# Five single moves beside the attention levels: residual input tiles, logits, last selector, last values' scaling, squares taken per selector

## The chip, the cores and the metric

The kernel runs on one core of a Trainium2 chip. The metric is the device time of one execution in microseconds (us), from the first instruction to the last. The engines are TensorE (PE in the rows; PEld is its weight load), VectorE (DVE), ScalarE (ACT), GpSimd (POOL) and SyncE (SP).

## The reference

Two residual blocks follow each other. With `ln` a plain layer norm:

```python
x = x + ln(attention(ln(x)))          # x: 8 x 1024 x 128
x = x + ln(moe(ln(x)))

# attention: 8 heads of 64, a gated linear recurrence over time
q, k, v = heads(xn @ Wq), heads(xn @ Wk), heads(xn @ Wv)
alpha = sigmoid(heads(xn @ Wa + ba))
k = k / max(norm(k), 1e-12)
S = a_t * S + k_t v_t^T               # a scan over 1024 steps
o_t = S^T q_t
out = o @ Wo + residual

# moe: top 2 of 8 experts (softmax gate), swiglu with 176 units, plus one shared swiglu mlp
```

## The kernel before

The 8192 tokens are worked in 16 groups `g` of 512 (4 tiles of 128). The first half of the program is attention, the second the experts; only attention is touched here.

Attention replaces the scan by a binary tree over positions: for each half `c` of the heads (two pairs of heads) there are seven levels `l`, for runs of 1, 2, 4, ... 64 positions. In a level, TensorE multiplies keys with queries (`level`, L669 for level 0, L672 for 1, L676 for 2 to 4, L679 for 5 and 6), VectorE then multiplies queries and keys by the products of the gates (`update`, L916) and, in the first five levels, puts the scores into place with masked copies (`merge`, L930 and L939). From level 5 on, ScalarE copies scores (`spread` L799, `place` L790). One group is thus 14 steps, (c, l) = (0, 0) to (1, 6), and level l + 1 waits for level l's update.

All other work of TensorE is laid beside these levels by a table written by hand, `BESIDE`: for each step a list of items (kind, group offset, number). The kinds are k, q, a, v (projections of keys, queries, gates and values by `split3`, three matmuls of 512 columns, L290 to L292), s (the squared norms of the keys: "selector" matmuls of 2 columns, L635), w (scores times values, L698), f (states times queries, L713), o (output projection, L298), kv (products for the states, L642), r (keys turned back to tokens, L650), x and t (transposes, L627), l (the router's logits of group g - 2, L631).

Those items that need a bank of PSUM take the two banks `PJ[0]` and `PJ[1]` in turn, in the order in which they stand in the table. So an item waits until the item two places ahead of it has been read out (`bank_free`, L592): by VectorE for s (`key_squares`, L945, counted by `n_read`), v (`scale_values`, L956, `v_scaled`) and kv (`states`, L973, `s_step`), by ScalarE for the rest (`take`, counted by `act_evac`; L757 and L758 for k, L763 for q, L769 for a, L777 for l, L779 for r). w, f and o use other banks.

ScalarE goes through its copies in one fixed order: in each step first `spread` and `place`, then the takes of that step's items, then what else the step has: in (1, 4) the normalised attention output `OSUM` (L429), in (1, 5) the residual input tiles `X1` of the coming group (L429). GpSimd makes gate products (L866), the q products of level 0 (`one_run`, L853), the norms' roots (L872) and the layer norms' roots (L420 to L424). The waits are semaphores; each engine works in program order.

Of the kernel before, what the change touches and what calls it, by code (L numbers as in the profile page):

```python
# [21 lines left out]
ALU = mybir.AluOpType  # L22
# [6 lines left out]
NT = 4  # L29
GT = NT * P  # L30
NG = B * SEQ // GT
# [13 lines left out]
LN_EPS, NORM_EPS = 1e-5, 1e-12  # L45
# [181 lines left out]
def build(nc, x, Wq, Wk, Wv, Wa, ba, Wo, gamma, beta, gate_w, w_gate, w_up, w_down, sw_gate, sw_up, sw_down,  # L227
# [4 lines left out]
    with top:  # L232
        def sbuf(ctx, name, shape, dt=F32):
            return ctx.enter_context(nc.sbuf_tensor(name, shape, dt))
# [68 lines left out]
        def add_residual(v, s, bank, slot, n):  # L303
            v.wait_ge(s.wo_done, n)
            nc.vector.tensor_tensor(OSUM[:, :, :], bank[:, :].rearrange("p (t d) -> p t d", d=D), X1[:, slot, :, :], ALU.add).then_inc(s.wo_read, 1)
            v.wait_ge(s.wo_read, n)

        def by_tile(w, i):
            return w[:, i, 0:EF].rearrange("p (t u) -> p t u", u=P)
# [62 lines left out]
        with att:  # L372
# [8 lines left out]
            N2 = sbuf(att, "N2", [P, 2, NT, 4])  # L381
# [15 lines left out]
            PJ = [att.enter_context(nc.psum_tensor(f"PJ{i}", [P, GT], F32)) for i in range(2)]  # L397
# [28 lines left out]
            def apply(row, src, dst):  # L426

                for t in range(NT):
                    last = nc.scalar.activation(dst(t), src(t), ACT.Identity, scale=RSA[:, row, t:t + 1], bias=NBA[:, row, t:t + 1])  # L429
                return last  # L430
# [46 lines left out]
            with nc.Block() as block:  # L477
                s = A[0]
# [57 lines left out]
                def _(v):  # L536
# [23 lines left out]
            STEPS = [(g, c, l) for g in range(NG) for c in range(2) for l in range(NL)]  # L560
            LEADING = [(kind, 0, n) for kind, n in (("k", 0), ("a", 0), ("k", 1), ("q", 0), ("s", 0), ("q", 1), ("s", 1), ("a", 1), ("a", 2), ("a", 3))]
# [5 lines left out]
            at_item = {it: i for i, it in enumerate(items)}  # L567

            nth_made, nth_taken, made, taken = {}, {}, 0, 0
# [17 lines left out]
            with nc.Block() as block:  # L587
                s = A[1]
# [153 lines left out]
                def _(act):  # L742
# [60 lines left out]
                    def fed_tiles(g):  # L803

                        act.wait_ge(s.x2_root, g + 1)
                        apply(PLAIN[FED], tile_of(g), lambda t: XH2[:, t, :]).then_inc(s.xh2_ready, 1)
# [3 lines left out]
                    for g, c, l in STEPS:  # L810
                        if l == BLOCKS:
                            spread(g, c)
                        if l >= BLOCKS:
                            place(g, c, l)
                        for it in plan[g, c, l]:
                            take(it)
                        if (c, l) == (0, 2):
                            act.wait_ge(s.in_root, g + 1)
                            apply(PLAIN[COMING] if g == NG - 1 else TWICE, tile_of(g + 1), lambda t: XHAT[:, t, :]).then_inc(s.xhat_ready, 1)
                        elif (c, l) == (0, 3) and g >= 2:  # L820
                            fed_tiles(g - 2)
                        elif (c, l) == (1, 4) and g:
                            act.wait_ge(s.out_root, g)
                            apply(PLAIN[ATTENDED], lambda t: OSUM[:, t, :], lambda t: OSUM[:, t, :]).then_inc(s.normed, 1)
                        elif (c, l) == (1, 5) and g < NG - 1:
                            if g:
                                act.wait_ge(s.wo_read, g)
                            apply(PLAIN[COMING], tile_of(g + 1), lambda t: X1[:, (g + 1) % 2, t, :]).then_inc(s.x1_ready, 1)
                        if (g, c, l) == (NG - 2, 1, 0):
                            act.wait_ge(s.exp_in, 1)  # L830
                            nc.scalar.activation(LG[:, OPENING, :], LG[:, OPENING, :], ACT.Exp).then_inc(s.exp_done, 1)
                        if g == NG - 1 and c and l in (2, 3):
                            act.wait_ge(load_ffn, 8 * 16)
                            nc.scalar.activation(by_tile(GUH, l - 2), by_unit(GUR, l - 2), ACT.Copy)
                            nc.scalar.activation(GUH[:, l - 2, EF:], GUR[:, l - 2, EF:], ACT.Copy)
# [67 lines left out]
                def _(v):  # L903
# [34 lines left out]
                            mask = MASK[:, MASK_AT[l]:MASK_AT[l] + 2 * NT * m].unsqueeze(1).unsqueeze(3).broadcast_to([P, 2, 2 * NT * m, sz])  # L938
                            nc.vector.copy_predicated(out, mask, got).then_inc(s.merged, 1)  # L939

                    def key_squares(g, c):

                        for n in (2 * c, 2 * c + 1):
                            v.wait_ge(s.proj_done, nth_made["s", g, n])
                            nc.vector.tensor_scalar(N2[:, c, :, 2 * (n % 2):2 * (n % 2) + 2], PJ[at_item["s", g, n] % 2][:, 0:NT * 2].rearrange("p (t h) -> p t h", h=2),  # L945
                                                    NORM_EPS ** 2, None, ALU.max).then_inc(s.n_read, 1)

                    def scale_values(g, t):

                        if t == 0:  # L950
                            v.wait_ge(s.rn_ready, half(g, 1) + 1)
                            if g:
                                v.wait_ge(s.kv_done, half(g - 1, 1) + 1)
                        v.wait_ge(s.proj_done, nth_made["v", g, t])
                        by_head = lambda ap: ap.rearrange("p (a h d) -> p a h d", a=2, d=DH)
                        nc.vector.tensor_tensor(by_head(V[:, t, :]), by_head(PJ[at_item["v", g, t] % 2][:, :]),  # L956
                                                RN[:, :, t, :].unsqueeze(3).broadcast_to([P, 2, 4, DH]), ALU.mult).then_inc(s.v_scaled, 1)
# [18 lines left out]
                    OPENING_PARTS = [(NG - 2, 1, 5), (NG - 1, 0, 2), (NG - 1, 0, 4), (NG - 1, 0, 5), (NG - 1, 1, 3)]  # L976
                    opening = Routing(LG[:, 0:NT, :], W8, [r[:, :, :] for r in R1], CH, CHT)
                    key_squares(0, 0)
                    v.wait_ge(load_rest, 16)
                    statistics(link, COMING, tile_of(1), s.in_stat)  # L980
                    for g, c, l in STEPS:
                        for i in range(2):
                            update(g, c, l, i)
                        if (c, l) == (1, 0) and g:
                            add_residual(v, s, OB[0], (g - 1) % 2, g)
                        if l < BLOCKS:
                            merge(g, c, l)
                        if (c, l) == (0, 0) and g >= 2:
                            v.wait_ge(s.x_new, g - 1)
                            statistics(link, FED, tile_of(g - 2), s.x2_stat)  # L990
                        elif (c, l) == (0, 1) and g:
                            states(g - 1, 1)
                        elif (c, l) == (0, 3):
                            key_squares(g, 1)
                        elif (c, l) == (0, 5):
                            scale_values(g, 0)
                        elif (c, l) == (0, 6):
                            scale_values(g, 1)
                            scale_values(g, 2)
                        elif (c, l) == (1, 0):  # L1000
                            scale_values(g, 3)
                        elif (c, l) == (1, 1):
                            states(g, 0)
                        elif (c, l) == (1, 2) and g:
                            statistics(link, ATTENDED, lambda t: OSUM[:, t, :], s.out_stat)
                        elif (c, l) == (1, 4) and g < NG - 1:
                            key_squares(g + 1, 0)
                        elif (c, l) == (1, 6) and g < NG - 1:
                            v.wait_ge(s.in_root, g + 1)
                            statistics(link, COMING, tile_of(g + 2), s.in_stat)  # L1010
                        if (g, c, l) == (NG - 2, 0, 5):
                            centre(link, OPENING, s.exp_in)
                        elif (g, c, l) in OPENING_PARTS:
                            v.wait_ge(s.exp_done, 1)
                            v.wait_ge(load_ffn, 8 * 16)
                            route(link, OPENING_PARTS.index((g, c, l)), opening, s.routed)
# [8 lines left out]
        with moe:  # L1025
# [83 lines left out]
            with nc.Block() as block:  # L1109
                s = M[0]  # L1110
# [282 lines left out]
            with nc.Block() as block:  # L1393
                s = M[1]
# [69 lines left out]
```

## Time and profile before

| | |
|---|---|
| median of 3 runs | 1453.72 us (1453.23 to 1461.25) |
| the profiled execution | 1452.99 us, its span 1451.2 us |
| TensorE busy | 1322.1 us, 91% of the span |
| VectorE, GpSimd, ScalarE busy | 1010.3, 852.5, 824.5 us |
| mean granted TensorE clock | 0.956 of full speed (2.4 GHz) |

The span starts at the first instruction. Groups 0 to 15 of attention take it from 43.5 us to about 880 us, some 51.3 us a group; the experts take the rest. A busy share says how much an engine did, not what the others waited for; for that one looks at single steps.

### The profile page before, as it was taken

Reading aid. Unit: us, or ns where it says so; the run is one execution under the profiler, and the core shown is the slowest. Engines: PE = TensorE matmul, PEld = TensorE weight load, DVE = VectorE, ACT = ScalarE, POOL = GpSimd, SP = SyncE. Lnnn points to the kernel's source line nnn. Section 1 sums busy time; section 2 is a strip of 40 time slices with the busy share of each in tenths; the row PEclk is TensorE's granted clock in tenths of the full one; section 3 lists DMA queues with packets and bytes.
Section 4 is the critical chain, followed back from the end, with each engine's and each line's share of the span. In section 5 each row is a group of like instructions: output and inputs, shape, how many; then the busy total and the mean of one; then the engine's idle time right before and its main releaser. Section 6 shows DMA issues by size and latency. Waiting matters only on the chain. (4 is left out here: it accounts for less than half of the span.)

```text
span 1451.2 us, 49271 instructions
## 1 busy us (share of the span) xinstructions
PE 1322.1 (91%) x20656; PEld 1053.2 (73%) x20656; DVE 1010.3 (70%) x2161; ACT 824.5 (57%) x1512; POOL 852.5 (59%) x934
## 2 busy tenths in 40 slices
PE   1799999999999999999999887699999999999997
PEld 0578777877877777787787775467777777777775
DVE  0687787778778777776877886875565656565564
ACT  2455565565565557556556654365566666665564
POOL 2643674574475467456546625466666767676665
PEclk9898999989999999999999987899999999999998
DMA  8000000000000000000000000000000000000000
GB/s 228 7 4 3 3 3 3 3 3 3 4 3 3 3 3 4 3 4 3 3 3 3 3 3 1 1 8 8 9 8 8 7 7 7 7 7 14 7 8 15
DMA packets 17688, 15.56 MB, mean 11 GB/s; under 512 B 2785, under 2 KB 14929, under 8 KB 17489
## 3 DMA queue, kind: packets, MB, share of 16 engines
q1 hardware_dynamic: 17488, 12.65, 3.1%
q8 instruction: 156, 2.56, 0.8%
q14 instruction: 44, 0.35, 0.1%
HBM read 8.45 MB, written 4.19 MB: 9 GB/s over the span
## 5 line engine op out<-in xcount | busy, mean ns | idle before, releaser
L1307 POOL TENSOR_TENSOR HGL<-HG,HGH 128x512 fp32r<-128x512 f32 x224 | 289.6, 1297 | 175.3 <-ACT HGH L1252 172.9
L916 DVE TENSOR_TENSOR Z<-Z,TT 128x512 f32<-128x512 f32 x384 | 272.4, 750 | 89.9 <-PE L L679 79.5
L1343 DVE TENSOR_TENSOR TU<-SG,U 128x512 f32<-128x512 f32 x176 | 119.9, 681 | 146.0 <-PE U L292 80.2
L1259 ACT ACTIVATE SG<-G 128x512 f32<-128x512 f32 x224 | 133.1, 594 | 115.8 <-PE G L292 115.8
L1252 ACT ACTIVATE HGH<-HG 128x512 fp32r<-128x512 f32 x224 | 140.8, 629 | 61.2 <-DVE HG L1347 56.6
L757 ACT ACTIVATE Z<-PJ 128x512 f32<-128x512 f32 x64 | 38.4, 600 | 185.4 <-PE PJ L292 185.4
L853 POOL TENSOR_TENSOR Z<-Z,AL 128x512 f32<-128x512 f32 x64 | 87.9, 1383 | 64.1 <-ACT Z L763 36.4
L1347 DVE TENSOR_TENSOR HG<-TU,C 128x512 f32<-128x512 f32 x176 | 120.9, 687 | 6.1
L290 PE MATMUL PJ<-XH,WL 128*128 128x512 f32 x192 | 100.5, 523 | 26.7 <-PEq L477 17.0
L676 PEld LDWEIGHTS L<-Z 64*64 64x64 f32 x6144 | 102.3, 138 | 22.9 <-DVE Z L916 19.7
L676 PE MATMUL L<-Z 64*64 64x32 f32 x6144 | 113.4, 223 | 2.5 <-DVE Z L916 2.3
L421 POOL TENSOR_SCALAR VAR<-MVA 128x4 f32<-128x4 f32 x47 | 22.9, 487 | 155.8 <-DVE MVA L409 153.5
L939 DVE COPY_PREDICATED AC<-MASK,L 128x512 f32<-128x512 uint32 x128 | 109.9, 858 | 1.1
L290 PE MATMUL G<-XH,GUL 128*128 128x512 f32 x224 | 95.5, 427 | 7.7 <-PEq L1177 4.0
L1206 PE MATMUL Y<-HGH,WDL 128*128 128x512 f32 x224 | 94.0, 420 | 8.2 <-POOL HGL L1307 7.7
L290 PE MATMUL U<-XH,GUL 128*128 128x512 f32 x224 | 91.1, 407 | 9.7 <-DVE TU L1343 9.6
L872 POOL TENSOR_TENSOR RN<-N,HALF 128x16 f32<-128x16 f32 x32 | 94.8, 2961 | 2.5 <-DVE N L945 2.5
L866 POOL TENSOR_TENSOR TT<-TT 128x256 f32<-128x256 f32 (+2 forms) x192 | 86.0, 448 | 15.1
L291 PE MATMUL U<-XL,GUH 128*128 128x512 f32 x224 | 89.8, 401 | 0.0
L291 PE MATMUL G<-XL,GUH 128*128 128x512 f32 x224 | 89.3, 399 | 0.0
L292 PE MATMUL U<-XH,GUH 128*128 128x512 f32 x224 | 89.0, 397 | 0.0
L292 PE MATMUL G<-XH,GUH 128*128 128x512 f32 x224 | 89.0, 397 | 0.0
(187 smaller groups left out, 3240.6 us busy)
## 6 DMA issues: line engine op xcount, KB each, us to landing
out<-X SPq DMA_DIRECT2D x16, 256.0 KB, 2.3
GUR<-in_L_ffn_w_gate SPq DMA_DIRECT2D x1, 704.0 KB, 17.7
GUR<-in_L_ffn_w_up SPq DMA_DIRECT2D x1, 704.0 KB, 6.7
WD<-in_L_ffn_w_down SPq DMA_DIRECT2D x1, 704.0 KB, 6.3
X<-in_L_attn_x SPq DMA_DIRECT2D x1, 256.0 KB, 3.1
Z<-in_L_attn_Wq SPq DMA_DIRECT2D x1, 256.0 KB, 3.3
Z<-in_L_attn_Wk SPq DMA_DIRECT2D x1, 256.0 KB, 3.9
Z<-in_L_attn_Wv SPq DMA_DIRECT2D x1, 256.0 KB, 4.2
```

What stands on the lines that cost most here:

```text
L290: nc.tensor.matmul(out, wl, xh, start=True, stop=False)
L291: nc.tensor.matmul(out, wh, xl, start=False, stop=False)
L292: return nc.tensor.matmul(out, wh, xh, start=False, stop=True)
L676: last = nc.tensor.matmul(out, keys(p, h, cols), seconds, start=True, stop=True)
L872: nc.gpsimd.tensor_tensor(RN[:, c, :, :].rearrange("p t h -> p (t h)"), N2[:, c, :, :].rearrange("p t h -> p (t h)"), HALF[:, 0:NT * 4], A ...
L916: nc.vector.tensor_tensor(z, z, run, ALU.mult).then_inc(s.up, 1)
L939: nc.vector.copy_predicated(out, mask, got).then_inc(s.merged, 1)
L1252: nc.scalar.activation(HGH[0:rows, n % RING, :], HG[0:rows, n % RING, :], ACT.Copy).then_inc(s.hgh_done, 1)
L1259: nc.scalar.activation(SG[0:rows, n % 2, :], G[n % 2][0:rows, :], ACT.Silu).then_inc(s.silu_done, 1)
L1307: nc.gpsimd.tensor_tensor(HGL[0:rows, n % RING, :], HG[0:rows, n % RING, :], HGH[0:rows, n % RING, :].bitcast(F32), ALU.subtract).then_inc ...
L1343: nc.vector.tensor_tensor(TU[:, n % 2, :], SG[:, n % 2, :], U[n % 2][:, :], ALU.mult).then_inc(s.tu_done, 1)
L1347: nc.vector.tensor_tensor(HG[:, n % RING, :], TU[:, n % 2, :], C[j][:, :], ALU.mult).then_inc(s.hg_done, 1)
```

## The change

Five entries are moved.

- `X1`, the residual input tiles of the next group, is made by ScalarE in step (1, 1) in place of (1, 5).
- l, the logits, goes from (0, 5) to (1, 2), between k and a.
- s of the next group's second pair ("last selector") goes from (1, 4) to (1, 5), between q and a.
- `scale_values(g, 3)` is done ahead of `merge` in (1, 0), where it stood behind it.
- `key_squares` takes one selector at a time: in (0, 3) the first is read ahead of `merge` and the second behind it, and for the next group one is read in (1, 4) and one in (1, 5).

```diff
-                      (0, 5): [("o", -1, 0), ("l", -2, 0), ("v", 0, 1)],
+                      (0, 5): [("o", -1, 0), ("v", 0, 1)],
...
-                      (1, 2): [("k", 1, 0), ("a", 1, 0)],
+                      (1, 2): [("k", 1, 0), ("l", -2, 0), ("a", 1, 0)],
                       (1, 3): [("f", 0, 0), ("k", 1, 1)],
-                      (1, 4): [("s", 1, 0), ("q", 1, 0), ("s", 1, 1)],
-                      (1, 5): [("q", 1, 1), ("a", 1, 1)],
+                      (1, 4): [("s", 1, 0), ("q", 1, 0)],
+                      (1, 5): [("q", 1, 1), ("s", 1, 1), ("a", 1, 1)],
...
-                        elif (c, l) == (1, 5) and g < NG - 1:
+                        elif (c, l) == (1, 1) and g < NG - 1:
                             if g:
                                 act.wait_ge(s.wo_read, g)
                             apply(PLAIN[COMING], tile_of(g + 1), lambda t: X1[:, (g + 1) % 2, t, :]).then_inc(s.x1_ready, 1)
...
-                    def key_squares(g, c):
-
-                        for n in (2 * c, 2 * c + 1):
-                            v.wait_ge(s.proj_done, nth_made["s", g, n])
...
+                    def key_squares(g, n):
+
+                        at = 2 * (n % 2)
+                        v.wait_ge(s.proj_done, nth_made["s", g, n])
...
+                        if (c, l) == (1, 0):
+                            scale_values(g, 3)
+                        elif (c, l) == (0, 3):
+                            key_squares(g, 2)
                         if l < BLOCKS:
                             merge(g, c, l)
...
                         elif (c, l) == (0, 3):
-                            key_squares(g, 1)
+                            key_squares(g, 3)
...
-                        elif (c, l) == (1, 0):
-                            scale_values(g, 3)
...
-                        elif (c, l) == (1, 4) and g < NG - 1:
-                            key_squares(g + 1, 0)
+                        elif (c, l) in ((1, 4), (1, 5)) and g < NG - 1:
+                            key_squares(g + 1, l - 4)
```

Below, each fence is a stretch of one engine's program; the waits in brackets are the semaphores of that row, "PJ<-XH,WL" is the first matmul of a projection and "PJ<-SELH,KSQ" a selector.

TensorE in (1, 4) and (1, 5), before, from the last selector on: s, then level 5, then q and a.

```order
439 L635 MATMUL PJ<-SELH,KSQ 128x2 [waits a1_act_evac,a1_n_read]
440 L635 MATMUL PJ<-SELH,KSQ 128x2 x3
441 L679 MATMUL L<-Z 32x32 [waits a1_merged,a1_up]
442 L679 MATMUL L<-Z 32x32 x15
443 L679 MATMUL L<-Z 32x32 [waits a1_merged,a1_up]
444 L679 MATMUL L<-Z 32x32 x15
445 L290 MATMUL PJ<-XH,WL 128x512 [waits a1_xl_ready,a1_act_evac]
446 L291 MATMUL PJ<-XL,WH 128x512
447 L292 MATMUL PJ<-XH,WH 128x512
448 L290 MATMUL PJ<-XH,WL 128x512 [waits a1_xl_ready,a1_n_read]
449 L291 MATMUL PJ<-XL,WH 128x512
450 L292 MATMUL PJ<-XH,WH 128x512
```

The same place, changed:

```order
439 L679 MATMUL L<-Z 32x32 [waits a1_merged,a1_up]
440 L679 MATMUL L<-Z 32x32 x15
441 L679 MATMUL L<-Z 32x32 [waits a1_merged,a1_up]
442 L679 MATMUL L<-Z 32x32 x15
443 L290 MATMUL PJ<-XH,WL 128x512 [waits a1_xl_ready,a1_n_read]
444 L291 MATMUL PJ<-XL,WH 128x512
445 L292 MATMUL PJ<-XH,WH 128x512
446 L635 MATMUL PJ<-SELH,KSQ 128x2 [waits a1_act_evac]
447 L635 MATMUL PJ<-SELH,KSQ 128x2 x3
448 L290 MATMUL PJ<-XH,WL 128x512 [waits a1_xl_ready,a1_act_evac]
449 L291 MATMUL PJ<-XL,WH 128x512
450 L292 MATMUL PJ<-XH,WH 128x512
```

The selector went behind q. As the banks go in turn, a (row 448) now waits for `act_evac`, ScalarE's copy of that q, where it waited for `n_read`, VectorE's read of the selector.

ScalarE in (1, 5) and (1, 6), before: spread, place, q (L763), a (L769), the residual tiles (L429), place.

```order
253 L799 ACTIVATE AT<-AC 64x16x64
254 L790 ACTIVATE AT<-L 32x16x32 [waits a1_spread,a1_lv_done]
255 L790 ACTIVATE AT<-L 32x16x32
256 L763 ACTIVATE Z<-PJ 128x128x2x2 [waits a1_lv_done,a1_q_one,a1_proj_done]
257 L769 ACTIVATE AL<-PJ,BA 128x512 [waits a1_up,a1_t_ready,a1_q_one,a1_proj_done]
258 L429 ACTIVATE X<-X,NBA,RSA 128x128 [waits a1_wo_read]
259 L429 ACTIVATE X<-X,NBA,RSA 128x128 x3
260 L790 ACTIVATE AT<-L 64x16x64 [waits a1_lv_done]
```

The same place, changed:

```order
254 L799 ACTIVATE AT<-AC 64x16x64 [waits a1_merged,a1_within_done]
255 L799 ACTIVATE AT<-AC 64x16x64
256 L790 ACTIVATE AT<-L 32x16x32 [waits a1_spread,a1_lv_done]
257 L790 ACTIVATE AT<-L 32x16x32
258 L763 ACTIVATE Z<-PJ 128x128x2x2 [waits a1_lv_done,a1_q_one,a1_proj_done]
259 L769 ACTIVATE AL<-PJ,BA 128x512 [waits a1_up,a1_t_ready,a1_q_one,a1_proj_done]
260 L790 ACTIVATE AT<-L 64x16x64 [waits a1_lv_done]
```

Four copies (L429) left the place between a and the last place; q's copy still stands behind spread and place.

TensorE in (0, 5), before: the output projection, the logits (L631), the values (L290 with the operands changed round).

```order
521 L298 MATMUL OB<-WO,OT 128x128 [waits a1_ot_ready]
522 L298 MATMUL OB<-WO,OT 128x128 x7
523 L631 MATMUL PJ<-GW,XT 128x8 [waits a1_act_evac,a1_v_scaled]
524 L631 MATMUL PJ<-GW,XT 128x8 x3
525 L290 MATMUL PJ<-WH,XL 128x512 [waits a1_act_evac]
```

The same place, changed:

```order
521 L298 MATMUL OB<-WO,OT 128x128 [waits a1_ot_ready]
522 L298 MATMUL OB<-WO,OT 128x128 x7
523 L290 MATMUL PJ<-WH,XL 128x512 [waits a1_v_scaled]
524 L291 MATMUL PJ<-WL,XH 128x512
525 L292 MATMUL PJ<-WH,XH 128x512
```

The wait for VectorE's read of the values ahead (`v_scaled`) passed from the logits to the values; the logits now stand in (1, 2) and wait there for `s_step`, as a did.

## Rows read from the trace of the kernel before

**Rows 1.** TensorE in time, group 8 from (1, 4) on: start, length, work, [idle<-releaser]

```profile
496.90 1.27 PE L676 MATMUL L<-Z 64*64 64x32 f32 x64
...
503.49 0.63 PE L290 MATMUL PJ<-XH,WL 128*128 128x512 f32 x1
...
506.09 0.50 PE L290 MATMUL PJ<-XH,WL 128*128 128x512 f32 x1 [0.31 <-ACT Z L763]
...
507.69 1.14 PE L669 MATMUL L<-Z 64*64 64x32 f32 x64
509.82 1.23 PE L650 MATMUL PJ<-ident,Z 128*128 128x128 f32 x8 [0.99 <-ACT AL L769]
...
512.00 1.17 PE L672 MATMUL L<-Z 64*64 64x64 f32 x64
```

**Rows 2.** ScalarE in time, the same stretch of group 8

```profile
500.00 0.60 ACT L763 ACTIVATE Z<-PJ 128x512 f32<-128x512 f32 x1 [1.83 <-PE PJ L292]
500.49 1.64 ACT L429 ACTIVATE OSUM<-OSUM,NBA,RSA 128x128 f32<-128x128 f32 x4
502.03 2.11 ACT L799 ACTIVATE AT<-AC 64x1024 f32<-64x1024 f32 x2
504.23 1.19 ACT L790 ACTIVATE AT<-L 32x512 f32<-32x512 f32 x2
505.44 0.60 ACT L763 ACTIVATE Z<-PJ 128x512 f32<-128x512 f32 x1
...
506.65 1.64 ACT L429 ACTIVATE X<-X,NBA,RSA 128x128 f32<-128x128 f32 x4
```

**Rows 3.** TensorE: (1, 4) of group 4; (0, 0), (0, 1), (0, 3) of 5; (0, 3) of 9

```profile
289.06 1.27 PE L676 MATMUL L<-Z 64*64 64x32 f32 x64
...
300.94 1.14 PE L669 MATMUL L<-Z 64*64 64x32 f32 x64
...
304.18 1.17 PE L672 MATMUL L<-Z 64*64 64x64 f32 x64
...
312.19 1.14 PE L676 MATMUL L<-Z 64*64 64x32 f32 x64
...
519.00 1.14 PE L676 MATMUL L<-Z 64*64 64x32 f32 x64
```

**Rows 4.** Stretches of time: busy time of each engine (instructions), granted clock, DMA

```profile
293.20:299.90 6.70, 6.70 (x106) 5.41 (x107) 3.72 (x5) 6.54 (x12) 4.29 (x3) 0.53 0.01 2
316.60:319.90 3.30, 3.30 (x63) 2.78 (x57) 2.01 (x3) 1.69 (x4) 3.06 (x5) 0.50 0.02 5
500.90:504.20 3.30, 3.30 (x71) 2.84 (x71) 2.55 (x3) 3.23 (x6) 2.00 (x2) 0.50 0.00 0
...
814.90:818.20 3.30, 3.30 (x50) 2.36 (x50) 0.98 (x8) 3.30 (x8) 2.89 (x3) 0.50 0.00 0
```

**Rows 5.** TensorE in time, group 14 in (1, 6)

```profile
814.50 0.50 PE L290 MATMUL PJ<-XH,WL 128*128 128x512 f32 x1 [1.69 <-ACT Z L763]
```

**Rows 6.** VectorE: update of (0, 0) and of (1, 0), group 8; last, GpSimd beside the first

```profile
457.17 2.25 DVE L916 TENSOR_TENSOR Z<-Z,AL 128x512 f32<-128x512 f32 x2 [0.60 <-PE L L669]
...
484.38 1.30 DVE L916 TENSOR_TENSOR Z<-Z,AL 128x512 f32<-128x512 f32 x2 [0.37 <-PE L L669]
...
456.82 1.04 POOL L866 TENSOR_TENSOR TT<-AL 128x512 f32<-128x512 f32 x1
```

**Rows 7.** TensorE in time, the logits in (0, 5), group 8

```profile
477.66 1.06 PE L631 MATMUL PJ<-GW,XT 128*128 128x8 f32 x8 [0.43 <-DVE V L956]
478.57 0.49 PE L290 MATMUL PJ<-WH,XL 128*128 128x512 f32 x1
```

**Rows 8.** Weight load of w in (1, 1), and of a in (1, 2), group 8

```profile
488.35 1.76 PEld L698 LDWEIGHTS OB<-AT,V 128*64 128x64 f32 x32 [0.67 <-issue]
...
493.32 0.19 PEld L290 LDWEIGHTS PJ<-XH,WL 128*128 128x128 f32 x1 [0.52 <-DVE S L973]
```

**Rows 9.** ScalarE in time, its idle stretch behind (1, 1), group 8

```profile
493.28 0.60 ACT L757 ACTIVATE Z<-PJ 128x512 f32<-128x512 f32 x1 [5.92 <-PE PJ L292]
```

More of the change, by code:

```diff
@@ L939, in merge @@
                             nc.vector.copy_predicated(out, mask, got).then_inc(s.merged, 1)
-                    def key_squares(g, c):
-                        for n in (2 * c, 2 * c + 1):
-                            v.wait_ge(s.proj_done, nth_made["s", g, n])
-                            nc.vector.tensor_scalar(N2[:, c, :, 2 * (n % 2):2 * (n % 2) + 2], PJ[at_item["s", g, n] % 2][:, 0:NT * 2].rearrange("p (t h) -> p t h", h=2),
-                                                    NORM_EPS ** 2, None, ALU.max).then_inc(s.n_read, 1)
+                    def key_squares(g, n):
+                        at = 2 * (n % 2)
+                        v.wait_ge(s.proj_done, nth_made["s", g, n])
+                        nc.vector.tensor_scalar(N2[:, n // 2, :, at:at + 2], PJ[at_item["s", g, n] % 2][:, 0:NT * 2].rearrange("p (t h) -> p t h", h=2),
+                                                NORM_EPS ** 2, None, ALU.max).then_inc(s.n_read, 1)
                     def scale_values(g, t):
@@ L978, in _ @@
                     key_squares(0, 0)
+                    key_squares(0, 1)
                     v.wait_ge(load_rest, 16)
```

## The prediction

> **What bounds the kernel now.** I read the kernel's order first and then three views of time: TensorE's timeline of one group, ScalarE's timeline of the same stretch, and the same places in other groups. TensorE looks full, so it is tempting to count its work and to call every moved matmul free or dear by its own length. The timelines say something else: which engine ends the waits changes from step to step, and it is the sum of the stretches so bound that makes the 51.3 us of a group.
>
> I name the start of (1, 4) T. In group 8 T is 496.90, (0, 0) of the next group starts at 507.69 = T + 10.79, and the r items behind it at 509.82 = T + 12.92, after 0.99 us of idle put down to ScalarE's gates [rows 1]. The reader should see in [rows 2] that ScalarE has no gap from the first q on (T + 3.10): OSUM, spread, place, q, a, residual tiles run end to end, so q's copy ends at 505.44 + 0.60 = T + 9.14 whatever TensorE does in between. **From T to the r items ScalarE is the bound.** Group 4 shows it: there TensorE ran at 1.2 GHz for most of 6.7 us (0.53 granted [rows 4]) and reached (0, 0) only at 300.94 - 289.06 = T + 11.88, yet (0, 1) began at 304.18 = T + 15.12 [rows 3], against 512.00 = T + 15.10 in group 8 [rows 1].
>
> VectorE does not forget the delay, though. Group 5 began (0, 0) 1.09 us later after T than group 9 did, and its (0, 3) came at 312.19 - 289.06 = 23.13 in place of 519.00 - 496.90 = 22.10 [rows 1, 3]: 1.03 of the 1.09 us came through. VectorE is loaded from level 0's end to (0, 3), so a late (0, 0) makes a late group even where TensorE's next step was on time.
>
> In (1, 0) to (1, 3) VectorE is the bound again: a's weights in (1, 2) wait 0.52 us for the states [rows 8]. So I expect a matmul moved into these steps to be partly free, and one moved into the stretch behind T to matter only by what ScalarE must do for it.
>
> The clock: in each group TensorE falls to 1.2 GHz once, right behind the stretch selector, q, selector (the selectors stream 2 columns a matmul), as in 500.9 to 504.2 of [rows 4]. There it costs nothing, since ScalarE is what TensorE then waits for.
>
> **The change part by part.** The sum is made for one group and taken 13.5 times (15 passages from group to group, the first and the last counted in part).
>
> *Last selector, the term that decides.* Selector, q, q, selector, a: the banks go in turn, so a now needs the bank of the q just ahead, and waits for ScalarE's copy of it. Before, a's bank was freed by VectorE's small read, and a started at 503.49 = T + 6.59 [rows 1]. ScalarE's order in front of that copy is unchanged (OSUM, spread, place), so the copy ends at T + 9.14 and a starts at about T + 9.19 (0.05 us after the copy, as the 506.09 row does). TensorE has the same work ahead of a as before, so it is there by T + 6.59, or by T + 5.2 if the low clock, worth 1.4 us as worked out below, does not fall in this stretch. It stands for 2.6 to 4.0 us, released by nothing else. Behind a come a (0.80, the distance of the projections at 506.09 and 506.89, half of 507.69 - 506.09), level 6 (1.1), two more gates (1.6): (0, 0) at T + 12.7 in place of T + 10.79, that is 1.9 us late, and 0.95 of it comes through: **+1.8**. Queued behind the waiting a are all of TensorE, and with it VectorE's update of level 6 and GpSimd's q product, whose start needs this a.
>
> *Its clock.* In group 14 a wait of 1.69 us for the same kind of copy [rows 5] was followed by 3.3 us at 1.2 GHz [rows 4]; here the wait is about twice as long, so I take it that the clock falls in every group, now with no cover, since everything behind a is TensorE's own path. Price: in group 4 the second half of the 6.7 us at 1.2 GHz put (0, 0) at 11.88 in place of 10.79 and ate the 0.31 idle too [rows 1, 3]: 1.4 us for 3.4 us. Part of such a stretch can fall into the standing time; 0.8 to 1.4, I take 1.15, through to (0, 3): **+1.1**.
>
> *Residual tiles.* They leave the end of ScalarE's chain (1.64 us, 506.65 [rows 2]) and go where it is idle for 5.92 us [rows 9]: no cost. Their removal takes away the 0.99 us of idle at the r items [rows 1], but group 5, which had no such idle, reached (0, 3) no earlier after its (0, 0) (312.19 - 300.94 = 11.25 against 519.00 - 507.69 = 11.31 us [rows 1, 3]): VectorE bounds there. Gain 0. Without the cover of that idle stretch they would cost 1.64.
>
> *Logits.* Out of (0, 5): 478.57 - 477.66 = 0.91 us of TensorE, and with the group late against GpSimd's norms the 0.43 us for VectorE's read goes too [rows 7]: -1.35. Into (1, 2): they wait for the states as a did, then put their 0.91 in front of a: +0.8, less than 0.91 because a wait of 0.1 is there to take. Together **-0.6**.
>
> *Values' scaling.* The last values are scaled one merge earlier, and w need not wait 0.67 us [rows 8]; but VectorE's sum of work up to the states is the same, and it is the bound, so w's gain ends as a longer wait for the states: 0, at best -0.1.
>
> *Squares.* In (0, 3) one read of 0.15 us changes place with a merge: 0, at worst +0.1.
>
> *VectorE beside GpSimd.* Level 0's update takes 2.25 us in (0, 0) and 1.30 in (1, 0) for the same two instructions; beside the first GpSimd runs its largest gate product [rows 6]. With (0, 0) late, GpSimd is at its smaller products by then: between 0 and -0.95, I take **-0.3**, since small ones still collide. On this the Trainium skill has a rule (SBUF — State Buffer, "Who interferes with whom"): a VectorE instruction with two SBUF inputs and a GpSimd instruction that reads SBUF hold one port in turn, whole instructions at a time. By it the full 0.95 could come back once the large product is past, and the sum would be 9 us lower.
>
> *The pair in (0, 3).* There selector, q, selector stay together. Before, the groups came so regularly that this pair was followed by the low clock only now and then (twice in all; 316.6 to 319.9 [rows 4] is one). With groups of another length it is met about every second time, at 1.5 us (the 1.4 above, nothing covers it): **+0.75**, less 2 x 1.5 = 3 us in all for the two that were there.
>
> Sum: 1.8 + 1.1 - 0.6 - 0.3 + 0.75 = 2.75 us a group; 13.5 x 2.75 = 37, less 3 is +34. On the profiled execution's 1452.99 us that is 1487; the median of the runs lies 0.7 above it: **1488 us**, slower by 2.4%.
>
> **The rivals.** *The wait alone* (nothing is lost to the clock, the port gives back a good part): 1.8 - 0.6 - 0.2 = 1.0 a group, 1467 us. For it speaks that low stretches cost nothing before; against it, that they did so only under ScalarE's chain.
> *The pair every time*: if the new length of a group keeps the pair of (0, 3) in the same place against the clock, as the old length kept the one of (1, 4), 1.5 in place of 0.75 and the full 1.4: 3.75 a group, 1502 to 1508 us.
> *Faster*: the wait of a costs nothing because ScalarE is at q in time. The place is the order OSUM, spread, place ahead of q's copy; it decides at T + 5.2, when TensorE can come to a. If the copy ended there, the low stretch of (1, 4) would be gone (-1.4), the 0.31 idle too, and with the logits' -0.6 a group would be 2.3 shorter: 1422 us. Against it: in [rows 2] the copy ends at T + 9.14, and nothing in the change shortens what stands ahead of it.
> *It does nothing*: the stand of 2.6 to 4.0 us is real but is taken out of waits further on. The idle that can be had per group is 0.31 + 0.99 + 0.43 + 0.52, and of these the 0.99 has been shown to give nothing. 1453 to 1460 us.
>
> **How the numbers follow.** Forecast (1470 to 1500): 0.68. The pair every time: 0.12. The wait alone: 0.10. Nothing: 0.06. Faster: 0.04. The range takes the forecast's ends from the two bounds of the clock (0.8 to 1.4), of the port (0 to -0.95) and of the pair (0 to 1.5): low 1.8 + 0.8 - 0.6 - 0.6 = 1.4 a group, 1470; high 1.8 + 1.4 - 0.6 + 1.5 = 4.1, 1506. About 1% (14 us) is what a measurement of this kernel can tell from no change; half of the wait-alone case lies under it. So faster 0.04, same 0.10, slower 0.86.
>
> **What would show each step.** Right: a row in (1, 5) of every group, L290 of a with 3 to 4 us idle released by ScalarE's L763; low clock over level 6 and the gates behind it; no wait at r; (0, 0) at T + 13.5 to T + 14.3; (0, 5) near 3.6 us in place of 5. Wrong: a starts before T + 8, or group lengths under 52 us. The prediction fails most easily on the clock: how often the low stretches come and what they cover.

## The result, and the profile after

The changed kernel takes **1531.13 us** (median of 4 runs, 1522.55 to 1536.43) against 1453.68 us before (4 runs). The ratio is 1.0517, with a 95% interval of 1.0466 to 1.0569. The prediction was 1488 us, with a range of 1470 to 1506: the sign was right, and the loss was 77 us where 34 were forecast. The profiled execution took 1522.55 us (span 1520.8, mean granted clock 0.940, against 0.956 before).

The totals of the changed kernel's page, engine by engine, hardly tell anything:

```profile
PE 1339.7 (88%) x20656; PEld 1070.6 (70%) x20656; DVE 1031.5 (68%) x2161; ACT 830.0 (55%) x1512; POOL 847.8 (56%) x934
```

The place where the prediction looked tells more. This is TensorE from (1, 4) of group 8 on, the stretch of [rows 1]; T is now 533.96.

```profile
533.96 1.14 PE L676 MATMUL L<-Z 64*64 64x32 f32 x64
...
538.31 0.95 PE L635 MATMUL PJ<-SELH,KSQ 128*128 128x2 f32 x8
543.01 0.79 PE L290 MATMUL PJ<-XH,WL 128*128 128x512 f32 x1 [3.76 <-ACT Z L763]
543.60 0.63 PE L291 MATMUL PJ<-XL,WH 128*128 128x512 f32 x1
...
544.59 1.97 PE L679 MATMUL L<-Z 64*64 64x64 f32 x32
546.49 0.74 PE L290 MATMUL PJ<-XH,WL 128*128 128x512 f32 x1
547.07 0.39 PE L291 MATMUL PJ<-XL,WH 128*128 128x512 f32 x1
...
548.32 0.90 PE L669 MATMUL L<-Z 64*64 64x32 f32 x48
```

(The last row is longer than shown; the view ends inside it.) Three things stand there. The projection of a starts at T + 9.05 behind 3.76 us of idle; before, it started at T + 6.59. From a to the middle of the next gate TensorE runs at half speed: L290 takes 0.79 us where it takes 0.50 at full speed, and level 6 takes 1.97 where it took 1.15 in the kernel before:

```profile
504.64 1.15 PE L679 MATMUL L<-Z 64*64 64x64 f32 x32
```

And (0, 0) comes at T + 14.36, where it was at T + 10.79. The wait is met in every group, as the changed kernel's list of waits says (engine, line, released by: us in total, times, longest):

```profile
PE PJ L290 <- ACT Z L763: 54.9, 15, 3.8
```

ScalarE's timeline of the same stretch shows why a stood. It is [rows 2] with the residual tiles taken off its end:

```profile
537.41 1.64 ACT L429 ACTIVATE OSUM<-OSUM,NBA,RSA 128x128 f32<-128x128 f32 x4
538.95 2.11 ACT L799 ACTIVATE AT<-AC 64x1024 f32<-64x1024 f32 x2
541.15 1.18 ACT L790 ACTIVATE AT<-L 32x512 f32<-32x512 f32 x2
542.36 0.60 ACT L763 ACTIVATE Z<-PJ 128x512 f32<-128x512 f32 x1
544.70 0.69 ACT L769 ACTIVATE AL<-PJ,BA 128x512 f32<-128x512 f32 x1 [1.74 <-PE PJ L292]
```

q's copy ends at 542.96 = T + 9.00; T + 9.14 was worked out from [rows 2]. So the wait is what the prediction said, to 0.14 us. The clock is not. The two windows of the changed kernel ahead of a and behind it (busy time and instructions of each engine, then the granted clock) show a low stretch that begins in the standing time and goes on for 4 us behind it, 6.8 us in all:

```profile
539.50:543.00 3.50, 0.00 (x0) 0.00 (x0) 0.00 (x0) 3.32 (x5) 2.11 (x2) 0.60 0.00 0
543.00:547.00 4.00, 3.99 (x36) 3.11 (x37) 1.24 (x1) 1.08 (x2) 1.54 (x2) 0.50 0.02 4
```

In the odd groups the stretch is as long but begins later in the wait. In the next group T is 590.54 and a starts at 599.59; of this window only 1.3 us lie ahead of a, and 5.4 us behind its start:

```profile
598.30:605.00 6.70, 5.41 (x40) 4.16 (x41) 2.66 (x2) 3.15 (x6) 2.88 (x3) 0.50 0.00 1
```

By the starts of the steps in both traces, a group (an even / an odd one, groups 8 and 9) is this long, in us:

| stretch | before | after | change |
| --- | --- | --- | --- |
| T to (0, 0) | 10.8 / 10.7 | 14.4 / 15.0 | +4.0 |
| (0, 0) | 4.31 | 3.11 | -1.2 |
| (0, 1) to (0, 3) | 10.4 / 10.8 | 11.4 / 12.4 | +1.3 |
| (0, 4), the pair's low clock | 3.3 / 3.1 | 3.3 / 4.65 | +0.8 |
| (0, 5) | 5.0 / 5.2 | 5.0 / 3.8 | -0.65 |
| (1, 1) and (1, 2) | 7.6 / 7.2 | 8.5 / 8.1 | +0.9 |
| whole group | 51.25 / 51.25 | 55.5 / 57.25 | +5.1 |

The steps not listed hardly changed.

### The profile page after: what moved, and what is told of

It reads as the page before. It is cut to its first block and busy times, and to the rows that moved or that the text cites. A ratio compares the mean times of both kernels' runs of the same rounds, so it can differ in the third digit from the quotient of the medians.

```text
span 1520.8 us, 49286 instructions
## 1 busy us (share of the span) xinstructions
PE 1339.7 (88%) x20656; PEld 1070.6 (70%) x20656; DVE 1031.5 (68%) x2161; ACT 830.0 (55%) x1512; POOL 847.8 (56%) x934
## 5 line engine op out<-in xcount | busy, mean ns | idle before, releaser
L916 DVE TENSOR_TENSOR Z<-Z,TT 128x512 f32<-128x512 f32 x384 | 306.2, 836 | 168.9 <-PE L L679 148.3
L290 PE MATMUL PJ<-XH,WL 128*128 128x512 f32 x192 | 103.8, 541 | 87.0 <-ACT Z L763 54.9
L676 PEld LDWEIGHTS L<-Z 64*64 64x64 f32 x6144 | 106.5, 143 | 22.2 <-DVE Z L916 12.1
L676 PE MATMUL L<-Z 64*64 64x32 f32 x6144 | 117.3, 228 | 2.1 <-DVE Z L916 2.1
L290 PEld LDWEIGHTS PJ<-XH,WL 128*128 128x128 f32 x192 | 40.7, 212 | 106.1 <-ACT Z L763 56.2
L290 PE MATMUL G<-XH,GUL 128*128 128x512 f32 x224 | 95.6, 427 | 8.2 <-PEq L1112 4.2
L421 POOL TENSOR_SCALAR VAR<-MVA 128x4 f32<-128x4 f32 x47 | 16.2, 344 | 154.7 <-DVE MVA L409 152.4
L290 PE MATMUL U<-XH,GUL 128*128 128x512 f32 x224 | 91.3, 408 | 9.6 <-DVE TU L1346 9.5
L790 ACT ACTIVATE AT<-L 32x512 f32<-32x512 f32 (+1 forms) x96 | 70.1, 730 | 44.8 <-PE L L679 41.4
L440 POOL TENSOR_TENSOR XL<-XTMP,XH 128x512 fp32r<-128x512 f32 x16 | 24.4, 1526 | 120.6 <-ACT XH L436 120.6
```

What stands on the lines that cost most here:

```text
L290: nc.tensor.matmul(out, wl, xh, start=True, stop=False)
L676: last = nc.tensor.matmul(out, keys(p, h, cols), seconds, start=True, stop=True)
L916: nc.vector.tensor_tensor(z, z, run, ALU.mult).then_inc(s.up, 1)
```

## The experiments

Where two theories are named: *the wait* is that the loss comes from a standing for q's copy, with the low clock behind it; *the logits* is that the logits in (1, 2) carry most of it; *the collisions* is that VectorE's updates beside GpSimd carry it. The kernel before was run again beside each set of experiments and took 1449 to 1455 us (medians); a ratio is to the kernel before of the same set, so versions are best compared by their ratios. The code excerpts are shortened where they end in a comment or in `...`.

### Which part of the change loses the time

**Selector back.** The changed kernel with the last selector, and VectorE's read of it, again in (1, 4):

```
(1, 4): [("s", 1, 0), ("q", 1, 0), ("s", 1, 1)],
(1, 5): [("q", 1, 1), ("a", 1, 1)],
```

> The changed kernel with only the last selector and its read put back into (1, 4); the other four moves stay. If a's wait for ScalarE's copy of q is the whole loss, the time returns to that of the kernel before, 1438 to 1460 us. If the logits in (1, 2) or VectorE's changed order carry a good part of the loss, it stays over 1470 us.

Measured: 1478.55 us (1461.92 to 1481.59), ratio 1.0108 [1.0032, 1.0185]. By its own words this is the second outcome, over 1470 us, so a's wait is not the whole loss; but T to (0, 0) is 10.7 us again in most groups, and 4.1 of the 5.2% are gone. Most of what is left sits in (1, 2) and (1, 3), which take 4.4 to 5.1 and, in most groups, 3.6 to 4.4 us, in place of 3.0 and 2.7. In (1, 3) of group 8 a low stretch stood, with TensorE busy throughout:

```profile
502.60:505.90 3.30, 3.30 (x59) 2.47 (x51) 2.23 (x8) 1.20 (x3) 2.35 (x4) 0.51 0.00 0
```

**Selector alone.** The kernel before with only the selector moved (and its squares read one by one):

```
(1, 4): [("s", 1, 0), ("q", 1, 0)],
(1, 5): [("q", 1, 1), ("s", 1, 1), ("a", 1, 1)],
```

> The kernel before with only the last selector's move and its read (the squares stay taken one by one). If a's wait is the whole loss: 1505 to 1535 us, as slow as the changed kernel. If the loss needs the other moves beside it: under 1490 us.

Measured: 1538.01 us (1531.34 to 1540.27), ratio 1.0539 [1.0483, 1.0595]. That is 3 us above the range given, and one of the five moves gives the whole loss. Its groups settle at 58.0 us, longer than those of the full change, since a low stretch falls at (0, 5) and (0, 6) in nearly every group (5.9 to 6.2 and 5.6 to 5.75 us for 5.1 and 4.2).

**The wait alone.** The kernel before, nothing moved; a waits in (1, 5) for the copy of the q ahead of it too:

```
if (c, l) == (1, 5) and it[0] == "a":
    pe.wait_ge(s.act_evac, nth_taken["q", it[1], 1])
beside(it)
```

> The kernel before, nothing moved, with one wait added: a in (1, 5) waits for ScalarE's copy of the q ahead of it. If the wait is the loss and the selector's new place only its cause: a starts at T + 9.1 and the time is 1510 to 1545 us, like the kernel with the selector's move alone. If the order of TensorE's items matters for itself, it stays under 1490 us.

Measured: 1533.74 us (1531.01 to 1535.77), ratio 1.0535 [1.0506, 1.0563]. TensorE's timeline in group 8 of this kernel has the same picture as the changed kernel's, with all five parts of the change absent:

```profile
546.52 0.80 PE L290 MATMUL PJ<-XH,WL 128*128 128x512 f32 x1 [2.59 <-ACT Z L765]
...
548.10 1.98 PE L679 MATMUL L<-Z 64*64 64x64 f32 x32
```

So it is the wait, not the place where the selector runs.

**Logits alone.** The kernel before with the logits in (1, 2) (and the squares one by one):

```
(0, 5): [("o", -1, 0), ("v", 0, 1)],
(1, 2): [("k", 1, 0), ("l", -2, 0), ("a", 1, 0)],
```

> The kernel before with the logits in (1, 2) and the squares taken one by one; selector, values and residual tiles as before. The version with the selector put back took 1478 us. If the logits carry that loss (they add 1.5 us to (1, 2) and a low stretch of the clock over (1, 2) and (1, 3)), this one takes 1468 to 1490 us. If not, 1450 to 1460.

Measured: 1460.12 us (1456.68 to 1464.94), ratio 1.0082 [1.0053, 1.0112]. They do lose, where I had booked a gain, but far too little to carry the result. In steady groups (0, 5) falls from 5.06 to some 4.27 and (1, 2) rises from 2.95 to 4.1, which nearly cancel (51.25 to 51.4 us a group); the rest of the loss lies in groups 4 to 9 and in 14, where further low stretches make a group 52 to 55 us long. The row of the changed kernel in (1, 2) shows them behind their wait for the states:

```profile
529.54 1.06 PE L631 MATMUL PJ<-GW,XT 128*128 128x8 f32 x8 [0.70 <-DVE S L973]
530.45 0.48 PE L290 MATMUL PJ<-XH,WL 128*128 128x512 f32 x1
```

**The other three.** The kernel before with the residual tiles, the values' scaling and the squares moved:

```
if (c, l) == (1, 0): scale_values(g, 3)      # a merge earlier
elif (c, l) == (1, 1) and g < NG - 1: ...    # residual tiles, from (1, 5)
```

> The kernel before with the three moves that leave TensorE's table alone: residual tiles in (1, 1), last values scaled ahead of the merge, squares one by one. If these are free or better, as the prediction had it: 1445 to 1456 us. If they carry the loss of the version with the selector put back, 1468 us or more.

Measured: 1448.64 us (10 runs), ratio 1.0000 [0.9974, 1.0027]. The waits that they were to remove at r and at w are gone, and the time is given back one step later: (0, 0) takes 3.11 in place of 4.31 and (0, 2) 4.15 to 4.26 in place of 2.93 to 3.03; (1, 1) takes 3.93 in place of 4.55 and (1, 2) 3.62 in place of 3.00 (even groups). That fits the prediction's reading that VectorE bounds both places.

### The wait and the clock behind it, taken apart

**q copied first.** The changed kernel, where ScalarE copies q in (1, 5) ahead of spread and place:

```
early = [it for it in plan[g, c, l] if (c, l) == (1, 5) and it[0] == "q"]
for it in early:
    take(it)
if l == BLOCKS:
    spread(g, c)
```

> The changed kernel, but in (1, 5) ScalarE copies q ahead of spread and place. If the place of that copy in ScalarE's order makes the loss, a starts near T + 5.7 in place of T + 9.05, the low clock behind it goes, and the time is 1440 to 1465 us. If a would wait for something else, it stays over 1490 us.

Measured: 1456.67 us (10 runs, 1453.11 to 1463.79), ratio 1.0009 [0.9983, 1.0036]. One copy that goes ahead of spread and place on ScalarE takes back nearly all of the 5.2%. In its trace (1462.72 us, 6 above its median) part of that is a quicker start (groups 0 and 1 are 6.2 us shorter than before); a group from 2 to 13 takes 52.8 us, against 51.6 before and 56.9 in the changed kernel. The rows of TensorE in group 8: a starts at T + 5.62, the wait is 0.33 us, a is at full speed, and a second wait, ScalarE's gates, now comes last behind it.

```profile
504.69 0.50 PE L290 MATMUL PJ<-XH,WL 128*128 128x512 f32 x1 [0.33 <-ACT Z L763]
...
505.59 1.15 PE L679 MATMUL L<-Z 64*64 64x64 f32 x32
...
508.70 0.50 PE L290 MATMUL PJ<-XH,WL 128*128 128x512 f32 x1 [1.07 <-ACT AL L769]
```

**Kept busy.** The changed kernel, where TensorE fills the wait with 14 further matmuls of 512 columns into the selector's bank (7 at the first passage), once VectorE has read it:

```
if (c, l) == (1, 5) and it[0] == "a":
    keep_busy(it)      # 14 x matmul(PJ[other], WH, XH)
beside(it)
```

> The changed kernel with 14 added matmuls of 512 columns in front of a in (1, 5), into the bank that the selector left, which nothing reads: TensorE is busy where it stood, a still starts at T + 9.05. If the clock behind the wait costs 1.8 us a group or more, the time falls by 20 to 35 us, to 1490 to 1510. If what is lost behind the wait is VectorE beside GpSimd, it stays within 8 us of the changed kernel.

Measured: 1517.48 us (1511.29 to 1525.49), ratio 1.0432 [1.0373, 1.0490]: 14 us less than the changed kernel (12 us by the ratios), where 20 to 35 were expected. TensorE's timeline at the end of group 4:

```profile
302.59 3.49 PE L736 MATMUL PJ<-XH,WH 128*128 128x512 f32 x14 [0.26 <-DVE N L954]
306.11 0.50 PE L290 MATMUL PJ<-XH,WL 128*128 128x512 f32 x1
...
307.00 1.15 PE L679 MATMUL L<-Z 64*64 64x64 f32 x32
...
309.67 1.14 PE L669 MATMUL L<-Z 64*64 64x32 f32 x64
```

At the place itself it works: a still starts at T + 9.06 (T is 297.05), but at full speed, and (0, 0) comes at T + 12.6 in place of T + 14.4 and 15.0. No row of TensorE from a to (0, 0) has idle in front of it in either kernel, so this is the price of the low clock behind the wait: **1.7 us** in even groups and **2.4 us** in odd ones, where I had 1.15. The windows of this kernel show a's stretch at 1.00, and where the rest of the gain went:

```profile
305.80:309.60 3.80, 3.77 (x43) 2.54 (x41) 1.87 (x2) 2.35 (x4) 1.73 (x2) 1.00 0.02 4
320.70:334.20 13.50, 13.50 (x181) 11.34 (x180) 7.08 (x11) 5.35 (x12) 10.96 (x13) 0.50 0.01 2
```

In 5 of groups 2 to 13 a low stretch of 14 us now covers the steps from (0, 2) to (0, 4), in a TensorE that is never idle there. Such a group takes 58.7 us, one without any low stretch 53.25 (three of the twelve); the other four have a short one in (1, 2) or (1, 3) and take 54.6 to 54.9.

This run also speaks to the collisions. All updates of the kernel (two groups of rows on its page, L925 here, for level 0 and for the rest) take 329.6 us in all, against 328.1 in the kernel before, and it is still 4.3% slower:

```profile
L925 DVE TENSOR_TENSOR Z<-Z,TT 128x512 f32<-128x512 f32 x384 | 279.2, 765 | 165.1 <-PE L L679 135.1 <-PE L L676 29.8
L925 DVE TENSOR_TENSOR Z<-Z,AL 128x512 f32<-128x512 f32 x64 | 50.4, 829 | 7.9 <-PE L L669 7.9
```

So a loss of that size does not need longer updates.

**Short q products.** The changed kernel, where GpSimd works out the q products of pairs 2 and 3 on 8 of 128 column groups. This leaves out part of the computation, and serves only to take the collision away.

```
n = 8 if p >= 2 and g else 128
by_fours(...)[:, 0:n]
```

> The changed kernel, but from group 1 on GpSimd's q products of the second half (L853 for pairs 2 and 3) work on 8 of 128 column groups, so part of the computation is left out. If GpSimd beside VectorE's update is what holds (0, 5) at 5.0 us in even groups (2.93 us for two updates that take 1.29 elsewhere, then 1.38 us of wait for the values), (0, 5) falls to about 3.6 us there and the time by 8 to 20 us. If the values wait for something else, (0, 5) stays at 5 us and the time within 5 us.

Measured: 1526.11 us (1500.83 to 1530.02). The four runs lie 29 us apart, three of them over 1524 us and one at 1500.83, so no ratio is given, and neither outcome is shown. What can be read is the place. In the changed kernel's (0, 5), group 8, VectorE's update takes 2.93 us beside GpSimd's product, and the values wait for what VectorE does next:

```profile
511.19 2.93 DVE L916 TENSOR_TENSOR Z<-Z,TT 128x512 f32<-128x512 f32 x2 [1.16 <-PE L L679]
514.05 0.68 DVE L956 TENSOR_TENSOR V<-PJ,RN 128x512 f32<-128x512 f32 x1
...
510.63 2.94 POOL L853 TENSOR_TENSOR Z<-Z,AL 128x512 f32<-128x512 f32 x2
...
514.78 0.50 PE L290 MATMUL PJ<-WH,XL 128*128 128x512 f32 x1 [1.38 <-DVE V L956]
```

With the products short, the same two places (the line numbers are one higher):

```profile
511.55 1.29 DVE L917 TENSOR_TENSOR Z<-Z,TT 128x512 f32<-128x512 f32 x2 [1.16 <-PE L L679]
...
513.51 0.49 PE L290 MATMUL PJ<-WH,XL 128*128 128x512 f32 x1
```

The wait is gone, and (0, 5) is 3.38 us in every group in place of 3.8 and 5.0. So the collision is shown at its place, at 1.0 us a group. What it costs the kernel is not: in the profiled execution (1527.23 us) further low stretches take the gain back (group 8 has one more in (1, 3) and takes 55.5 us as before), while the one run at 1500.83 us, of which there is no trace, is 22 us under the fastest of the changed kernel. That the collisions do not carry the whole loss rests on "kept busy", where the updates are no longer than before, and not on this run.

### What can be had from it

**q first, logits back.** The kernel of "q copied first" with the logits again in (0, 5):

```
(0, 5): [("o", -1, 0), ("l", -2, 0), ("v", 0, 1)],
(1, 2): [("k", 1, 0), ("a", 1, 0)],
```

> The changed kernel with ScalarE's copy of q ahead of spread and place, and the logits back in (0, 5). If the wait for that copy and the logits are the two losses, it is at least as fast as the kernel before: 1435 to 1453 us. If the clock simply falls somewhere else, 1455 to 1470.

Measured: 1448.11 us (10 runs), ratio 0.9993 [0.9967, 1.0019]. In groups 2 to 13 all but one run without any low stretch (mean granted clock of the run 0.980), and a group is 51.05 us, against 51.25 before, with one or two in each. This is the plainest sign that the old low stretch lay under ScalarE's chain and cost next to nothing.

**Logits beside w.** The same with the logits in (1, 1):

```
(1, 1): [("w", 0, 0), ("w", 0, 1), ("l", -2, 0), ("kv", 0, 0)],
```

> The version with q's copy first and the logits in (0, 5), but with the logits in (1, 1) behind w, ahead of kv. There TensorE waits later for VectorE's states, so 0.9 us a group should be hidden: 1430 to 1442 us. If the weak matmuls bring the low clock there as in (1, 2), or GpSimd's norms hold (0, 5) anyway: 1445 to 1460.

Measured: **1442.11 us** (1439.49 to 1442.98), ratio 0.9896 [0.9869, 0.9923], the only one clearly faster than the kernel before. Against "q first, logits back", (0, 5) falls from 5.04 to 4.16 us in group 8; (1, 1) rises from 3.93 to 5.07, but (1, 2) falls from 3.62 to 2.66, since the logits now run while a would have waited for the states: 0.7 us a group. They wait for nothing in (1, 1):

```profile
481.04 1.06 PE L631 MATMUL PJ<-GW,XT 128*128 128x8 f32 x8
482.03 1.15 PE L642 MATMUL PJ<-V,KTOK 128*64 128x64 f32 x32
```

A group without a low stretch takes 50.4 us; in 7 of groups 2 to 13 one falls behind the pair of (0, 3), and such a group takes 51.0 to 52.1. Over groups 2 to 13 of the two profiled executions the 0.7 us is so taken back whole: 51.2 us a group in both. And of the 10.5 us by which this execution beats that of the kernel before, 8.4 lie in groups 0 and 1 (93.9 us for 102.4) and 4.4 in groups 2 to 13. The ratio stands; that the logits' new place earns it is shown for its steps alone.

**q and a first.** The kernel of "q first, logits back", where a's copy too goes ahead of spread and place:

```
early = [it for it in plan[g, c, l] if (c, l) == (1, 5) and it[0] in "qa"]
```

> The version with q's copy first, with a's copy ahead of spread and place too. The third gate's bank then comes free early; if ScalarE's chain up to a's copy is what sets (0, 0), a group falls by about 0.9 us (r waits next for the gates' copies): 1430 to 1442 us. If VectorE and GpSimd set the group's length, nothing changes: 1445 to 1452.

Measured: 1482.06 us (1481.85 to 1487.68), ratio 1.0188 [1.0155, 1.0220], a miss for both theories. The 1.07 us wait for a's copy is gone from its place, but place now comes late, and level 0 and the r items wait for it. TensorE at (0, 0) of group 8, and the window behind it:

```profile
474.03 1.14 PE L669 MATMUL L<-Z 64*64 64x32 f32 x64 [1.49 <-ACT AT L790]
475.69 1.97 PE L650 MATMUL PJ<-ident,Z 128*128 128x128 f32 x8 [0.53 <-ACT AL L769]
```

```profile
475.30:478.70 3.40, 3.01 (x18) 2.68 (x20) 3.18 (x11) 2.11 (x4) 3.09 (x6) 0.50 0.00 0
```

In 7 of groups 2 to 13 a low stretch follows this wait, and (0, 0) takes 5.1 to 5.2 us. In the other five the same 1.5 us of wait is followed by none at that place, and (0, 0) takes 3.85.

**Both.** q and a first, and the logits beside w, that is the edits of the last two together:

> Both of these together. If the two gains add: 1418 to 1432 us. If one bound stands behind both: no faster than the better of the two.

Measured: 1449.56 us (10 runs, 1439.64 to 1457.49), ratio 0.9958 [0.9918, 0.9998]; less of a gain than the logits beside w have alone (0.9896). The two edits do not add, and the second outcome came: no faster than the better of the two. That one bound stands behind both is not shown by it; the wait of 1.5 us at level 0 is here too.

## Why the prediction was wrong, step by step

To separate the terms I take the length from T to (0, 4), mean of odd and even groups: 25.6 us before, 27.8 in "kept busy" (groups without a low stretch, which have the wait and not the clock), 29.7 in the changed kernel.

| term, us a group | forecast | measured | from |
| --- | --- | --- | --- |
| the wait of a | +1.8 | +2.2 | 27.8 - 25.6 |
| its clock, with VectorE beside GpSimd | +1.1 and -0.3 | +1.9 | 29.7 - 27.8 |
| logits, with values' scaling | -0.6 | +0.25 | (0, 5) -0.65, (1, 1) and (1, 2) +0.9 |
| the pair in (0, 3) | +0.75 | +0.8 | (0, 4) |
| residual tiles, squares | 0 | 0 | the run of the other three: 1.0000 |
| sum | +2.75 | +5.15 | |

The row of the wait takes "kept busy" for a kernel that has the wait alone. 13.5 times the difference of 2.4 is 32 us of the 43 by which the forecast fell short. Another 8 come from the profiled execution, which was the fastest of the four (1522.55 against a median of 1531.13), where the forecast put the median 0.7 above it.

**Right.** The releaser, the moment (T + 9.05 for T + 9.19), the wait's length inside the 2.6 to 4.0 us given, (0, 0) at T + 12.7 for the wait alone (12.6 in "kept busy"), that it comes through to (0, 3) and on (2.2 us of it stand at (0, 4)), and that no wait stands at the r items. Right too were the zeros: three parts of the change together move no time (ratio 1.0000), though two of them remove real waits. And "the pair about every second time" came out, in every odd group from group 7 on; as no row said how often, that is luck.

**Signs that were missed.** (0, 0) was to come at T + 13.5 to T + 14.3; it comes at T + 14.4 in even groups and T + 15.0 in odd ones. (0, 5) was to be near 3.6 us; it is 3.8 in odd groups and stays at 5.0 in even ones. The low end of the range was also added up with -0.6 for VectorE beside GpSimd where the bound named was -0.95; with that it is 1465 us, which changes nothing here.

**The step that failed: the size of "its clock".** I took 1.4 us for 3.4 us at 1.2 GHz from group 4, where the second half of a 6.7 us stretch had ScalarE's idle to fall into, and then took something off since part could fall into the standing time. In the changed kernel the stretch is 6.8 us in most groups, and only its first 2.8 us (even groups) or 1.4 us (odd groups) fall into the standing time; the rest, 4.0 or 5.4 us, lies over a, level 6 and the gates, all on the path. "Kept busy" prices it at 1.7 and 2.4 us in place of 1.15.

**The sign of "VectorE beside GpSimd".** I let the late (0, 0) slip past GpSimd's largest product, for -0.3 us. It did, as (0, 0) shows in VectorE's timeline of group 9, against 2.25 in [rows 6]:

```profile
549.83 1.41 DVE L916 TENSOR_TENSOR Z<-Z,AL 128x512 f32<-128x512 f32 x2
```

At that step more came back than I had: all level 0 updates together fell from 55.7 to 43.5 us. But both engines were late by unlike amounts, and other updates met products: in group 8, 2.96 us in (1, 6) and 2.40 in (0, 3) where each took some 1.3, and 2.93 in (0, 5), which took 1.29; (1, 5) lost its 2.38. All updates but those of level 0 got longer, as their group on the page shows (before: 272.4 us, mean 750 ns):

```profile
L916 DVE TENSOR_TENSOR Z<-Z,TT 128x512 f32<-128x512 f32 x384 | 306.2, 836 | 168.9 <-PE L L679 148.3
```

With level 0 that is 349.7 us for 328.1, 1.4 us a group more where I had 0.3 less. How much of it lies on the path was not measured.

The Trainium skill's rule on the shared port (SBUF — State Buffer, "Who interferes with whom") fits the one place that was tested: the update of (0, 5) ends 0.55 us behind the GpSimd product that it meets, and falls to 1.29 us when that is short. What fell was my use of it: here the shift did not take the collisions out, it gave them other partners.

**The logits.** I booked 0.8 us in (1, 2), their 0.91 less a wait of 0.1 that was there to take. They stand behind the wait for the states just as a did, and their whole 0.91 us and a longer wait are added: 1.15 alone, 1.5 with the values' scaling moved, which shortens (1, 1) and so makes (1, 2) start earlier against the same VectorE. The gain in (0, 5) was mis-sized as well: -0.65 us for the -1.35 booked. "Logits alone" has -0.8; in the changed kernel the even groups gain nothing there, as the update of 2.93 us stands in front of the values. In (1, 1), ahead of the wait, the same matmuls gain 0.7 us a group where no low stretch follows.

**What stays open.** Why the full change is no slower than the selector alone, though its logits cost something by themselves. In the traces the low stretches of the two lie in different steps ((0, 4) of odd groups; (0, 5) of all), but what puts them there was not settled, nor what brought the 14 us stretch of "kept busy". Nor did any run hold the clock fixed, so the split of the 1.9 us between clock and collisions rests on differences of steps.

## What to carry to other kernels

Before a bank is handed to the next item, look up what the engine that frees it does ahead of that: here a short read by VectorE was swapped for a copy by ScalarE that stood behind 4.9 us of ScalarE work, and one wait in a row of TensorE cost 5.3% of the kernel. Price such a wait twice, once for its length and once for the slow clock over what stands behind it, and take the second from a stretch that nothing covers. A filler item can gain only ahead of the wait it is to fill, not behind it, and here putting one copy first on the engine that is waited for did more than any move on the engine that waits.

## What the runs showed of the hardware

Low stretches of TensorE's clock moved rather than went. In "kept busy" the one behind a was gone and one of 14 us at 0.50 came up in a stretch with TensorE busy all of the 13.5 us read, at 5.4 us a group. In the kernel with q first and the logits back they were almost all gone (0.980 for the run) with no gain in time, since the old ones had been covered. So the mean granted clock of a run says little of its time by itself: 0.980 gave 1443.81 us and 0.971 gave 1442.48 in the profiled executions, and 0.950 (selector back) 1481.59 against 0.956 (before) 1452.99. What counts is the work over which a low stretch lies.
